# Layer 1 attention of a two-layer model: scores, arguments and reciprocals placed among the projections

## What was changed

`w1_parts`, an array of 32 KB per partition that the stage does not use, is set up behind the stage instead of ahead of it. In the room so gained y and r have a place for each of the eight pairs, and z, Gelu's result and the attention matrix have arrays of their own, so nothing of the attention has to wait for `xn`. In PSUM the scores have one bank (SB) instead of two, the q/k products one (QB) instead of two, and `weigh_values` writes to the banks of the v products. DVE normalises 19 of the tiles instead of 11, ACT 5 instead of 13. `keep_raw` is used for all pairs instead of the first six. Every engine's list is put in another order:

```diff
                 def project(p):
                     pe.wait_ge(xT_ready, 3 * p + 3)
-                    if p >= 2:
-                        pe.wait_ge(qk_raw, p - 1)
-                    if p == 1:
-                        pe.wait_ge(rel_sb, 1)
+                    if p >= 1:
+                        pe.wait_ge(qk_raw, p)
...
                 def scores(p):
-                    if p >= 2:
-                        pe.wait_ge(y_raw, p - 1)
+                    pe.wait_ge(q_sb, p + 1)
+                    pe.wait_ge(k_sb, p + 1)
+                    if p >= 1:
+                        pe.wait_ge(y_raw, p)
...
+                project(4)
                 pe.wait_ge(s_blank, 1)
-                pe.wait_ge(q_sb, 1)
-                pe.wait_ge(k_sb, 1)
                 scores(0)
-                pe.wait_ge(q_sb, 2)
-                pe.wait_ge(k_sb, 2)
-                scores(1)
-                pe.wait_ge(q_sb, PAIRS)
-                pe.wait_ge(k_sb, PAIRS)
-                pe.wait_ge(v_sb, PAIRS)
+                for p in range(5, PAIRS):
+                    for t in range(3 * p + 2, min(3 * p + 5, N)):
+                        turn(t)
+                    scores(2 * p - 9)
+                    project(p)
+                    scores(2 * p - 8)
+                scores(PAIRS - 1)
+                pe.wait_ge(v_sum, PAIRS)
                 for p in range(PAIRS):
-                    if p + 2 < PAIRS:
-                        scores(p + 2)
-                    if p >= 1:
-                        weigh_values(p - 1)
-                weigh_values(PAIRS - 1)
+                    weigh_values(p)
```

More of the change, by code:

```diff
@@ L1865, in _, with gather_remainders @@
                 pool.tensor_copy(rel[:], rel1[:].to_broadcast([32, 128])).then_inc(rel_wide, 1)
+                pool.memset(at[:, :, W:], 0.0).then_inc(attn_blank, 1)
                 pool.wait_ge(zero, 2)
-                for p in range(PAIRS):
+                def gather_remainders(p):
                     if p >= 2:
@@ L2001, in _ @@
-                attention(PAIRS - 1)
+                offset_v(3)
+                scale_pair(0)
+                scale_pair(1)
+                scale_pair(2)
+                offset_v(4)
+                dve.wait_ge(bias_sc, 1)
+                argument(0)
+                scale_pair(3)
+                argument(1)
+                scale_pair(4)
+                reciprocal(0)
+                offset_v(5)
+                argument(2)
+                reciprocal(1)
+                argument(3)
+                scale_pair(5)
@@ new lines, in _ @@
+                reciprocal(2)
+                offset_v(6)
+                argument(4)
+                reciprocal(3)
+                argument(5)
+                scale_pair(6)
+                offset_v(7)
+                argument(6)
+                scale_pair(7)
+                reciprocal(4)
+                argument(7)
+                reciprocal(5)
+                dve.wait_ge(attn_blank, 1)
+                attention(0)
+                attention(1)
+                reciprocal(6)
+                add_back(0)
@@ L2002, in _ @@
+                attention(2)
+                add_back(1)
+                attention(3)
+                reciprocal(7)
+                for p in range(4, PAIRS):
+                    add_back(p - 2)
+                    attention(p)
                 add_back(PAIRS - 2)
@@ L2057, in phi @@
                         act.wait_ge(attn, p - 1)
-                    act.activation(gl[:, p % 2], y[:, p % 2], ACT.Gelu).then_inc(gelu, 1)
+                    act.activation(gl[:, p % 2], y[:, p], ACT.Gelu).then_inc(gelu, 1)
+                load_table(act, m, ACT.Sqrt)
+                act.wait_ge(eps_set, 1)
+                deviation(0)
+                act.wait_ge(shift_done, 1)
+                scale(0)
+                scale(1)
+                keep(0)
+                deviation(1)
+                act.wait_ge(shift_done, 2)
+                scale(3)
+                keep(1)
+                scale(4)
+                keep(2)
+                scale(5)
+                keep(3)
+                keep(4)
+                keep(5)
+                keep_raw(0)
+                keep(6)
+                deviation(2)
+                keep(7)
+                keep(8)
+                keep_raw(1)
+                deviation(3)
+                for t in range(9, 12):
+                    keep(t)
+                keep_raw(2)
+                deviation(4)
+                load_table(act, m, ACT.Silu)
+                keep(12)
+                silu_qk(0)
+                silu_qk(1)
+                keep(13)
+                silu_qk(2)
+                keep(14)
+                keep_raw(3)
+                silu_v(0)
+                keep(15)
+                silu_qk(3)
+                keep(16)
+                silu_v(1)
+                for p in range(4, PAIRS - 1):
+                    keep(3 * p + 5)
+                    keep_raw(p)
+                    silu_qk(p)
+                    if p < PAIRS - 2:
+                        keep(3 * p + 6)
+                        keep(3 * p + 7)
+                    silu_v(p - 2)
+                silu_v(PAIRS - 3)
+                keep_raw(PAIRS - 1)
+                silu_qk(PAIRS - 1)
+                silu_v(PAIRS - 2)
+                silu_v(PAIRS - 1)
+                load_table(act, m, ACT.Gelu, 2)
                 for p in range(PAIRS):
```

182 lines of the change are left out of this document (75 added, 107 removed).

## What the kernel has to compute

```python
# x: (16, 165, 256); h is its input, to which the result is added
qk = silu(layernorm(x) @ Wqk + bqk)                 # 128 wide
q, k = qk * gamma[0] + beta[0], qk * gamma[1] + beta[1]
v = silu(layernorm(x) @ Wv + bv)                    # 256 wide
sim = q @ k.T / S + rel_pos_bias(rel_emb)           # 165 x 165 of each sequence
attn = (1.0 + erf((sim - mu) / (std * sqrt(2.0)))) * 0.5    # then causally masked
h = h + attn @ v
```

## Baseline

| what | us |
|---|---|
| median of 3 runs | 1020.84 (1017.98 to 1022.78) |
| time of the profiled execution | 1019.27 |
| span of its trace | 1017.5 |
| the stage, from its first instructions to those of the next | 616.9 to 718.2 |
| busy in the whole span | PE 853.1, DVE 682.7, ACT 572.4, POOL 241.7 |

### Its profile

How to read it: one execution, slowest core, us unless ns; L and a number is a source line. 1 busy time by engine, 2 the same in 40 slices (tenths; PEclk the granted TensorE clock), 3 DMA queues, 4 the chain that set the end, 5 groups by cost and what they waited for, 6 DMA issues and landing times. The chain is left out here.

```text
span 1017.5 us, 18962 instructions
## 1 busy us (share of the span) xinstructions
PE 853.1 (84%) x6148; PEld 725.8 (71%) x6149; DVE 682.7 (67%) x1622; ACT 572.4 (56%) x1490; POOL 241.7 (24%) x243
## 2 busy tenths in 40 slices
PE   6679999999997943999999984958752299999995
PEld 5468888888886832888888872734651179988885
DVE  5658888888886753676767643469647566666772
ACT  4649898898986523456464632451430355556661
POOL 1210111111110001334343420037020235545422
PEclk9769999999999956999999995977655589999998
DMA  9295000000000643556565527400530035555511
GB/s 326 74 250 189 1 0 0 0 0 0 0 0 8 162 101 144 186 166 192 169 188 174 183 40 174 168 1 1 159 109 0 26 122 131 129 129 127 128 21 21
DMA packets 72548, 101.71 MB, mean 100 GB/s; under 512 B 13320, under 2 KB 59945, under 8 KB 72201
## 3 DMA queue, kind: packets, MB, share of 16 engines
q1 hardware_dynamic: 60761, 85.10, 26.2%
q0 software_dynamic: 11520, 15.88, 8.6%
q10 hardware_dynamic: 224, 0.20, 0.1%
HBM read 81.52 MB, written 21.87 MB: 102 GB/s over the span
## 5 line engine op out<-in xcount | busy, mean ns | idle before, releaser
L993 ACT ACTIVATE probs<-psum,neg_max 128x165 f32<-128x165 f32 x384 | 139.6, 483 | 24.6 <-DVE neg_max L896 23.9
L1604 ACT ACTIVATE e_hT<-psum,b1T 128x128 f32<-128x128 f32 x224 | 61.0, 383 | 98.4 <-PE psum L1556 98.4
L896 DVE TENSOR_REDUCE neg_max<-psum 128x3 f32<-128x495 f32 x128 | 85.5, 669 | 42.2 <-PE psum L783 40.4
L1566 PE MATMUL psum<-w,e_hT 128*128 x448 | 101.4, 379 | 1.1 <-ACT e_hT L1604 1.1
L2382 PE MATMUL psum<-e_xT,e_w_parts 128*128 128x512 f32 x384 | 92.6, 400 | 2.1 <-DVE e_xT L2449 2.1
L2395 PE MATMUL psum<-e_w_parts,e_hT_high 128*128 128x256 f32 x512 | 94.0, 284 | 0.0
L1548 PE MATMUL psum<-w_split,e_xT 128*128 128x512 f32 x336 | 85.8, 405 | 7.4 <-DVE e_xT L1636 5.0
L1566 PEld LDWEIGHTS psum<-w,e_hT 128*128 128x128 f32 x448 | 83.0, 190 | 11.5 <-issue 1.3
L2420 ACT ACTIVATE e_h<-psum,e_b1T 128x512 f32<-128x512 f32 x64 | 44.1, 689 | 81.2 <-PE psum L2382 74.0
L2382 PEld LDWEIGHTS psum<-e_xT,e_w_parts 128*128 128x128 f32 x384 | 72.8, 191 | 19.6 <-issue 2.5
L2395 PEld LDWEIGHTS psum<-e_w_parts,e_hT_high 128*128 128x128 f32 x512 | 80.3, 192 | 0.0
(11 more groups left out here) (309 smaller groups left out, 1905.7 us busy)
## 6 DMA issues: line engine op xcount, KB each, us to landing
w_raw<-in_w SPq DMA_DIRECT2D x28, 1024.0 KB, 4.8
expert_w<-in_w SPq DMA_DIRECT2D x16, 1024.0 KB, 7.4
w<-in_w SPq DMA_DIRECT2D x8, 1024.0 KB, 11.7
h<-h SPq DMA_DIRECT2D x4, 720.0 KB, 7.4
h<-h SPq DMA_DIRECT2D x4, 600.0 KB, 6.0
text<-in_txt SPq DMA_DIRECT2D x4, 512.0 KB, 10.8
out<-h SPq DMA_DIRECT2D x2, 1024.0 KB
patches<-in_patches SPq DMA_DIRECT2D x4, 384.0 KB, 4.8
```

Source lines behind the costliest of these rows:

```text
L896: dve.tensor_reduce(nmax[:, u % 4, :], ps[:, ST + u % 4, 0:3 * SEQ] .rearrange("p (s t) -> p s t", s=3), AX.X, ALU.max, negate=True)\
L993: x = act.activation(p[:, u % 4, :, s], ps[:, ST + u % 4, s * SEQ:(s + 1) * SEQ], ACT.Exp, bias=nmax[:, u % 4, s:s + 1])
L1566: last = pe.matmul(ps[:, YB + n, 0:D], hT[:, c, :], w2f[:, bass.ds(e * (FK * D) + c * D, D)], start=(c == 0), stop=(c == FK - 1))
L1604: last = act.activation(hT[:, f * 4 + c, :], ps[:, TB + f, c * 128:(c + 1) * 128], ACT.Gelu, bias=b1T[:, bass.ds(e * FK + f * 4 + c, 1)])
```

## Measured

The edit saved 0.62% of the run time.

| what | before | changed |
|---|---|---|
| median, us | 1020.5 (1017.98 to 1022.78, 4 runs) | 1014.05 (1012.39 to 1014.79, 4 runs) |
| ratio of the two, 95% interval | | 0.9938 (0.9912 to 0.9963) |
| profiled execution, us | 1019.27 | 1012.39 |
| span of its trace | 1017.5 | 1010.5 |
| the stage, first instruction to that of the next | 616.94 to 718.31: 101.4 | 616.76 to 712.36: 95.6 |

The changed kernel is 0.6% faster, about 6.4 us. Of the 7.0 us by which the span is shorter, 5.8 lie in the stage, 0.2 ahead of it and 1.0 behind it; the last two weren't followed.

The account below looks back on a forecast made before the run. PE was taken to bound the projections and DVE the part from 677 to 718. The last addition was 688.75 + 17.8 + 4.0 + 1.05 + 1.1 = 712.7, 5.3 under 717.96, giving 1015.6 us, range 1010.5 to 1020.5.

Parts of the forecast that it names:

- the likeliest case: Whole stage: last addition at 712.7 give or take 2, 5.3 us less, a time of 1015.6 us; chance 0.45.
- the first rival: PE's clock in both gaps: it holds or returns at once, a time of 1010.0 to 1012.4 us; chance 0.20.
- Five projections to 655.5: Start of the stage: the single q/k bank costs 0.2 us a projection; projection 4 ends at 655.45 instead of 654.67.
- Two projections with scores, to 668.8: Projections 5 and 6 each take 4.79, 0.2 for the bank and 1.9 for two scores, PE nearly gapless to 668.8.
- DVE waits for POOL: Middle of the stage: DVE stands from 663.7 to 666.5 for POOL's zeros, and again to 675.1 for reciprocal 3.
- Scalings at 0.36 us: DVE's 16 scalings, moved under the projections, were counted at 0.36 us each, 5.8 in all.
- The clock at score 5 and projection 7: Behind the gap from 668.8 to 674.0: 3.5 us at half clock, losing 1.7, of which 1.55 reaches the first weighing.
- The first weighing: Start of PE's eight weighings: 687.2 at full clock, 688.75 with the half clock ahead of it.
- The clock in the tail: Weighings behind the second gap: 8 us at half clock, 4.0 us lost.
- Reciprocal 7 and the end: Weighing 4 stops 1.05 us for DVE's chain through reciprocal 7; the last addition ends 1.1 after the last weighing.
- the second: POOL's queue: its 3.5 us round slips once more, last addition 716.2, a time of 1019.1; chance 0.27, shared with longer low clock.
- the slow case: Whole tail at half clock: last addition 722.7, 4.7 us slower, a time of 1025.6; chance 0.08.

Follow-up runs that it names:

- pool_zeros_first: Changed kernel with POOL's zeros of pair 1 ahead of the gather of pair 6, and of pair 3 ahead of gather 7 and mask 0; 1010.35 us.
- clock_held: Changed kernel plus nine matmuls with no use in PE's gaps: three ahead of score 5, one ahead of score 7, five behind it; 1009.55 us.
- changed_again: The changed kernel unaltered, run once more for a second profile; 1012.12 us.
- scalings_only: Changed kernel with only Silu and the scalings among the projections, scores and all after them behind the last projection; 1011.81 us, ratio 0.9915 to before.
- recips_late: Changed kernel with DVE's reciprocals back behind the last argument and POOL's masks behind all its zeros; 1016.16 us, ratio 0.9961 to before.
- pool_and_clock: Changed kernel with POOL's zeros ahead of the gathers and six matmuls with no use, two ahead of score 7, four behind it; 1006.26 us, ratio 0.9875.

## Looking back

### Why the prediction came out as it did

The forecast was 1015.6 us; the median is 1014.05, inside the range. It lies between the likeliest case and the first rival's 1010.0 to 1012.4, 1.6 us from either. The chances went 0.45 to faster and 0.50 to no change by the 0.5% bound, so the side that came out (0.9938) was given slightly less than the other, and the interval, up to 0.9963, reaches over that bound. By its steps:

- **Five projections to 655.5.** First score at 655.26. The bank costs 0.27 us a projection, not 0.2; a start 0.3 us earlier covers it.
- **Two projections with scores, to 668.8.** Right: score 4 asks for PE at 668.9 and waits to 669.61.
- **DVE waits for POOL.** Right in place and size: 663.9 to 666.62 (forecast 666.5), and again to 675.16 (675.1). Score 5 starts at 674.06 (674.0). `pool_zeros_first` shows the cause: with another order of POOL both stops go and the first weighing comes 5.3 us earlier.
- **Scalings at 0.36 us.** A cost that was missed. Beside POOL those of pairs 4 and 6 take 0.56 to 1.01. Here it cost nothing, by luck: behind each of the two pairs DVE stood anyway, 2.71 us for POOL and 2.45 for projection 7. In `clock_held`, where projection 7 is faster, it cost 1.5.
- **The clock at score 5 and projection 7.** The place is right, but the term is mis-sized: half clock lasted from about 673.6 to 680.4, so over 6.3 us of work, where I took 3.5. From the start of score 5 to the end of projection 7 it takes 7.9 us, against 4.9 at full clock in `pool_zeros_first`: 3.0 lost instead of 1.7. Projection 7 ends at 682.0 instead of 680.4.
- **The first weighing.** 689.91 instead of 688.75, from the clock at projection 7.
- **The clock in the tail.** Mis-sized the other way: I took 8 us, one weighing (4.1 us) was slow. That is 1.9 lost instead of 4.0. `changed_again` with two slow weighings lost 3.5, so this term is not the same in each execution.
- **Reciprocal 7 and the end.** The stop is 0.93 (1.05). The last addition is at 711.68 (712.7): the two errors of the clock, 1.2 too little ahead of the weighings and 2.1 too much in them, half cancel. That the total came out so near is in part luck.
- **The rivals.** The clock fell in both gaps, so the first is false. POOL's round did not slip once more, so the second is. Seven of eight weighings were at full clock, so the slow case is false.

One view was wrong, though the forecast's number doesn't show it. I called the move of 18.9 us of reciprocals, 3.6 of arguments and 5.8 of scalings the offer, and weighed it by DVE's time. `scalings_only` shows that the scalings, with Silu ahead of them, bring the whole gain, and `recips_late` that the largest of the three is worth at most some 2 us. The scalings were the one piece that stood on the path with PE idle beside it and needed nothing from PE. The others were exchanged for PE time, for stops in POOL's list and for clock.

**What stays open.** `pool_zeros_first` has a stretch only 0.7 us shorter than the change in both its profiles, while its median is 3.7 lower. Part of it is the choice of executions: the first profile of `pool_zeros_first` is its slowest time (1013.51), that of the change its fastest (1012.39), and against `changed_again` the stretch is 2.4 shorter. Fewer slow weighings in the executions without a profile would do the rest, but no run shows it. Why one, two or four weighings run slow behind the same gap of 4.5 us isn't settled either.

### What to carry to other kernels

Before moving work under another engine's, ask of each piece whether it needs the engine that is the bound there: a piece that needs none of its time (the scalings) pays in full, one that does (the scores) is an exchange. In a strict list, the order can cost more than the amount: a gather that waits for data, ahead of a step that was ready, stopped DVE and through it PE. And look at the gaps that a reorder opens on PE: where PE was the bound behind a gap, six matmuls with no use in it were worth some 3 us (1010.35 to 1006.26, of which 1.0 lies in the kernel before beside them, 1019.88 and 1018.88). Where DVE was, such matmuls bought nothing, and one that stood ahead of useful work cost 0.97.

### What the runs showed of the hardware that I had not expected

- DVE's scaling of 330 columns comes every 0.36 us alone and every 1.04 beside POOL's additions (1.05 each), one for one. The reciprocals beside POOL took their 2.36 us unchanged.
- Behind a gap of 4.5 us in which the clock fell, it took one or two weighings (4.1 or 7.9 us) of gapless work until it was back in two profiles of one kernel, and four (16.4 us) in both profiles of another.
- Six matmuls of 512 columns, two ahead of score 7 and four behind it, held the clock at 1.00 to the end of the stage in `pool_and_clock`.
